# One group for the row tiles at the end of layer 0, and a new order in the set-up of layer 1

### What does this kernel compute?

```python
# layer 0: attention with relative positions, plus a global part
scores = (q @ k.T + einsum("bhqd,qkd->bhqk", q, rel_emb[dist])) / sqrt(8)
s = (gate * softmax(scores) @ v + (1 - gate) * global_attn) @ Wo.T + bo
x = x + s * silu(ffn0(xn))          # 8 experts, the two best by logit, one shared FFN
# layer 1: amplitudes and phases
xn = layernorm(x)
amp = softplus(xn @ W_amp.T)        # for q and k
phi = pi * tanh(xn @ W_phi.T)
amp = amp / sqrt(mean(amp * amp, head) + 1e-6)
scores = (q_cos @ k_cos.T + q_sin @ k_sin.T) / sqrt(8) * exp(score_log_scale)
s = softmax(causal(scores)) @ v @ Wo.T
weights, idx = top_k(softmax(xn @ gate_w.T), 2)
y = sum over chosen e of (silu(xs @ w1 + b1) @ w2 + b2) * (xs @ w3 + b3)   # xs = xn * weight
x = x + s * silu(y + shared_ffn(xn))
```

### What was edited?

The last group's maxima are reduced into PSUM and read from there, and the last subtraction moves from slot 36 to 33. The drain's rows are gated early and normalised as one group of four tiles. In layer 1's set-up the logarithms come ahead of the sines, the shared FFN's second half comes between the squares and the sines, and the second routing choice, the transposed weights and their spread over the partitions come later. In the load of the next batch each half's queries go ahead of its keys.

```diff
-X_GROUPS = (range(T - 1), range(T - 1, T))
-AT_SPREAD, AT_LAST = 33, 36
+AT_SPREAD, AT_LAST = 33, 33
+AT_WEIGHTS = 3
# SyncE: load_half, then layer 1
+                sp.wait_ge(de_out, due(de_out, c))
+                sp.dma_start(QR[0:ROWS, 8 * t:8 * t + 8, :], ...).then_inc(qr_in[t], 16)
                 sp.wait_ge(dk_out[t], due(dk_out[t], c))
                 ...KS[r:r + SLOTS * HD, t, :, :]... .then_inc(ks_in[t], 16)
-                sp.wait_ge(de_out, due(de_out, c))
-                sp.dma_start(QR[0:ROWS, 8 * t:8 * t + 8, :], ...).then_inc(qr_in[t], 16)
...
-                sp.wait_ge(wt_r, due(wt_r, b))
-                sp.dma_start(d_w.rearrange("e a s -> (e a) s"), WT[:, :]).then_inc(dw_out, 16)
-                sp.wait_ge(dw_out, due(dw_out, b))
-                spread(0)
-                spread(1)
                 ...parts1 written to d_c, and loaded to KL and QL...
-                for e in range(2, 4):
+                sp.wait_ge(wt_r, due(wt_r, b))
+                sp.dma_start(d_w.rearrange("e a s -> (e a) s"), WT[:, :]).then_inc(dw_out, 16)
+                sp.wait_ge(dw_out, due(dw_out, b))
+                for e in range(4):
                     spread(e)
# GpSimd
-                for n, tiles in enumerate(X_GROUPS):
-                    ...
-                    nc.gpsimd.tensor_tensor(rs[:, a:z], ve[:, a:z], half[:, a:z], ALU.pow).then_inc(rstd1, 1)
+                pool.wait_ge(var1, due(var1, b))
+                nc.gpsimd.tensor_tensor(rs[:, :], ve[:, :], half[:, :], ALU.pow).then_inc(rstd1, 1)
-                weighted(0)
-                weighted(1)
                 if not last:
                     for piece in range(2):
                         split_keys(b + 1, piece)
+                weighted(0)
+                weighted(1)
# TensorE
 def project(c):
-                    pe.wait_ge(wt_r, due(wt_r, c - 1))
+                    pe.wait_ge(lg_read1, due(lg_read1, c - 1))
...
-                pe.wait_ge(wm_r, due(wm_r, b))
-                for t in range(T):
-                    last = nc.tensor.transpose(PS[0:2 * E, B_PV, t * P:(t + 1) * P], WMK[:, t, :], w("ident"))
-                last.then_inc(wt_ps, 1)
                 ffn1_shared_out(b)
                 if more:
                     project(b + 1)
                     for s in range(TAIL_STEPS, FFN_STEPS):
                         ffn_one(b + 1, s)
+                        if s == TAIL_STEPS + AT_WEIGHTS:
+                            pe.wait_ge(qk_sb, due(qk_sb, b + 1))
+                            weights_turned(b)
+                else:
+                    weights_turned(b)
# ScalarE
-                act.wait_ge(tp_sb, due(tp_sb, b))
-                A(ATP, TP, ACT.Abs).then_inc(abs_r, 1)
...
                 shared1(0)
-                act.wait_ge(abs_r, due(abs_r, b))
-                A(SI, TP, ACT.Sin, scale=pi).then_inc(cos_r, 1)
-                A(CO, ATP, ACT.Sin, scale=-pi, bias=w("halfpi")).then_inc(cos_r, 1)
                 ...LNU = Ln(U1), both tiles...
-                for n, t in enumerate(ORDER1):
-                    act.wait_ge(amp_r, due(amp_r, b, n + 1))
-                    A(SQ[:, t, :], EX[:, t, :], ACT.Square).then_inc(sq_r, 1)
+                act.wait_ge(tp_sb, due(tp_sb, b))
+                A(ATP, TP, ACT.Abs).then_inc(abs_r, 1)
+                square(0)
+                shared1(1)
+                A(SI, TP, ACT.Sin, scale=pi).then_inc(cos_r, 1)
+                square(1)
+                act.wait_ge(abs_r, due(abs_r, b))
+                A(CO, ATP, ACT.Sin, scale=-pi, bias=w("halfpi")).then_inc(cos_r, 1)
                 ...Ln and Exp of the mean squares, parts of cos and sin...
-                shared1(1)
# VectorE, slots of layer 0
-                            V.tensor_reduce(M2[:, :], PS[0:H * G2, B_MISC, 0:P]..., AX.X, ALU.max)
+                            V.tensor_reduce(M2[:, :] if v < NU - 1 else PS[0:H * G2, B_S, 0:NQ], ...)
-                                                M2[:, None, :].to_broadcast([H * G2, H * G2, NQ]),
+                                                PS[0:H * G2, B_S, None, 0:NQ].to_broadcast([H * G2, H * G2, NQ]),
...
                     if i == AT_MIX:
-                        mix_and_stats(b, 0)
-                    if i == AT_MIX + 1:
-                        norm_group(b, 0)
-                    if i == AT_MIX + 3:
-                        xt_group(b, 0)
-                mix_and_stats(b, 1)
-                norm_group(b, 1)
-                xt_group(b, 1)
+                        gated(b, 0, T - 1)
+                    if i == AT_MIX + 2:
+                        mix_and_stats(b, 0, T - 1)
+                gated(b, T - 1, T)
+                mix_and_stats(b, T - 1, T)
+                norm_rows(b)
+                turn_rows(b)
# VectorE, set-up of layer 1
-                without(LG[:, :, :], OH1[:, :, :])
-                first_max(LG[:, :, :], m2[:, :], OH2[:, :, :])
-                ...WMK from OH1, OH2 and WM, then_inc(wm_r, 1)
                 ...EX times CO and SI into CS4...
+                shared_hh(1)
                 ...CS4 times RT...
-                dve.wait_ge(wt_ps, due(wt_ps, b))
-                V.tensor_copy(WT[:, :], PS[0:2 * E, B_PV, :]).then_inc(wt_r, 1)
                 ...rests and low parts...
-                shared_hh(1)
...
                 if more:
                     rests_of_setup(b + 1)
+                    second_choice()
                     for s in range(TAIL_STEPS, FFN_STEPS):
                         ffn_dve(b + 1, s)
...
+                        if s == TAIL_STEPS + AT_WEIGHTS:
+                            weights_copied()
+                else:
+                    second_choice()
+                    weights_copied()
```

More of the change, by code:

```diff
@@ L304, in program @@
             sem(n, T) for n in ("ctx_natural", "ctx_normed", "ctx_back_psum", "ctx_back", "attn_psum", "attn"))
-        var1, rstd1, xn1, xt_ps1, xt1 = (sem(n, 2) for n in ("var1", "rstd1", "xn1", "xt_psum1", "xt1"))
+        var1, rstd1, xn1, xt_ps1, xt1 = (sem(n) for n in ("var1", "rstd1", "xn1", "xt_psum1", "xt1"))
         v_ps1, lg_ps1, v_set1, lg_read1, abs_r, lge_r, lgx_r, wm_r, wt_ps, wt_r = (
@@ L371, in load_half @@
                     sp.wait_ge(s2_ps, due(s2_ps, c - 1, 24 * (t + 1)))
+                sp.wait_ge(de_out, due(de_out, c))
+                sp.dma_start(QR[0:ROWS, 8 * t:8 * t + 8, :], d_e[:, :, :, 8 * t:8 * t + 8, :].rearrange("t c d h s -> (t c d) h s")
+                             ).then_inc(qr_in[t], 16)
                 sp.wait_ge(dk_out[t], due(dk_out[t], c))
@@ L376, in load_half @@
                                  d_k[t, :, :, two * 8:two * 8 + 8, :].rearrange("c d a s -> (c d) a s")).then_inc(ks_in[t], 16)
-                sp.wait_ge(de_out, due(de_out, c))
-                sp.dma_start(QR[0:ROWS, 8 * t:8 * t + 8, :], d_e[:, :, :, 8 * t:8 * t + 8, :].rearrange("t c d h s -> (t c d) h s")
-                             ).then_inc(qr_in[t], 16)
             def rows_of(b):
@@ L598, in _, with transpose_rows @@
             pe.wait_ge(s_wa, 16)
-            def transpose_group(b, n):
-                pe.wait_ge(xn1, due(xn1, b, n + 1))
-                for t in X_GROUPS[n]:
+            def transpose_rows(b):
+                pe.wait_ge(xn1, due(xn1, b))
+                for t in range(T):
                     last = nc.tensor.transpose(bank(B_S + 2, P, t * P), XN[:, t, :], w("ident"))
@@ L814, in ffn1_shared, with weights_turned @@
                 mm(bank(B_U), w("tsw2", s * P, P), XT[:, :], start=True, stop=True).then_inc(hu1_ps, 1)
+            def weights_turned(b):
+                pe.wait_ge(wm_r, due(wm_r, b))
+                for t in range(T):
+                    last = nc.tensor.transpose(PS[0:2 * E, B_PV, t * P:(t + 1) * P], WMK[:, t, :], w("ident"))
+                last.then_inc(wt_ps, 1)
             def ffn1_shared_out(b):
@@ L985, in _ @@
                         global_part(b)
+                    if i == AT_SPREAD:
+                        spread_last_max(b)
                     for v in range(NU):
@@ L997, in _ @@
                             attn_out(b, c)
-                    if i == AT_SPREAD:
-                        spread_last_max(b)
-                    if i == AT_MIX + 3:
-                        transpose_group(b, 0)
-                transpose_group(b, 1)
+                transpose_rows(b)
                 pe.wait_ge(xt1, due(xt1, b))
@@ L1035, in _ @@
                         ffn_one(b + 1, s)
+                        if s == TAIL_STEPS + AT_WEIGHTS:
[3 more added lines that the diff above has]
+                    weights_turned(b)
+                if more:
                     ffn_out(b + 1, E)
@@ L1233, in expert_act, with square @@
                     A(C3[e % 2], bank(B_U), ACT.Identity, bias=w("b3", e, 1)).then_inc(c3_r, 1)
+                def square(n):
+                    act.wait_ge(amp_r, due(amp_r, b, n + 1))
+                    A(SQ[:, ORDER1[n], :], EX[:, ORDER1[n], :], ACT.Square).then_inc(sq_r, 1)
```

(42 more changed lines are left out.)

### What does the profiler show before the change?

One profiled execution on the slowest core, in us unless ns is written; L12 is line 12 of the kernel. 1 busy time (PEld: TensorE's weight loads), 2 busy tenths in 40 slices (PEclk: granted clock), 3 DMA queues, 4 the chain that ended last, 5 costly groups with the idle time before them and its releaser, 6 DMA issues.

```text
span 1128.3 us, 27570 instructions
## 1 busy us (share of the span) xinstructions
PE 859.1 (76%) x11828; PEld 553.6 (49%) x11848; DVE 705.0 (62%) x1299; ACT 578.5 (51%) x920; POOL 397.9 (35%) x247
## 2 busy tenths in 40 slices
PE   4988996679777897649977889757977778652966
PEld 2566774245346675316434677423633667420433
DVE  6557777556646778565843777766572478763651
ACT  2225774552354776453354487554345478542354
POOL 6103752033510754012811365203370077400720
PEclk8898997689998999669988799877998989675998
DMA  7901110098022211049204111008802221007400
GB/s 268 278 4 40 41 60 2 0 261 290 2 59 67 68 48 33 1 155 310 87 6 111 43 56 41 21 1 257 282 5 58 67 69 59 21 1 239 135 4 10
DMA packets 51641, 100.47 MB, mean 89 GB/s; under 512 B 5960, under 2 KB 39896, under 8 KB 47656
## 3 DMA queue, kind: packets, MB, share of 16 engines
q1 hardware_dynamic: 51520, 98.72, 29.2%
HBM read 68.85 MB, written 29.85 MB: 87 GB/s over the span
## 4 chain that ended last, share of the span: by engine, by line
PE 49%; DVE 22%; ACT 12%; DMA 6%; issue 6%; POOL 4%; SPq 1%; DVEq 0%; ACTq 0%; POOLq 0%
PE PS L675 6%; PE PS L655 5%; PE PS L660 5%; DVE R L1545 5%; POOL RG L541 3%; PE PS L912 3%; PE PS L742 3%; ACT RG L1282 3%; PE PS L863 3%; PE PS L845 3%; PE PS L830 2%; PE PS L777 2%; PE PS L735 2%; PE PS L835 2%; DMA QR<-d_e 2%
## 5 line engine op out<-in xcount | busy, mean ns | idle before, releaser
L541 POOL TENSOR_TENSOR RG<-RG,MB 128x1024 f32<-128x1024 f32 x84 | 199.1, 2402 | 146.7 <-DMA MB<-d_m 146.7
L1545 DVE TRANSPOSE_TENSOR_REDUCE R<-RG 128x32 f32<-128x1024 f32 x128 | 158.1, 1240 | 82.3 <-ACT RG L1179 79.9
L1179 ACT ACTIVATE RG<-PS 128x512 f32<-128x512 f32 x256 | 145.8, 600 | 100.7 <-PE PS L742 78.0
L1136 ACT ACTIVATE RG<-RG 128x1024 f32<-128x1024 f32 x128 | 135.5, 1062 | 30.2 <-POOL RG L541 19.7
L1708 DVE TENSOR_REDUCE M<-PS 128x1 f32<-128x512 f32 (+3 forms) x176 | 104.7, 637 | 58.0 <-PE PS L865 57.5
L1282 ACT ACTIVATE RG<-PS 128x384 f32<-128x384 f32 (+1 forms) x192 | 89.8, 543 | 55.5 <-PE PS L898 55.0
L777 PE MATMUL PS<-RG,VP 128*32 128x64 f32 x4096 | 92.9, 240 | 30.1 <-ACT RG L1136 29.4
L735 PE MATMUL PS<-QBD,KS 128*128 128x64 bf16 x2048 | 101.2, 198 | 12.8 <-DMA QR<-d_e 11.1
L742 PE MATMUL PS<-QR,ET 128*128 128x32 bf16 x2560 | 105.2, 194 | 0.5 <-issue 0.5
L735 PEld LDWEIGHTS PS<-QBD,KS 128*128 128x128 bf16 x2048 | 87.0, 102 | 35.9 <-issue 27.2
L777 PEld LDWEIGHTS PS<-RG,VP 128*32 128x32 f32 x4096 | 72.1, 122 | 61.1 <-ACT RG L1136 37.6
(11 more groups left out here) (257 smaller groups left out, 1539.7 us busy)
## 6 DMA issues: line engine op xcount, KB each, us to landing
MB<-d_m SPq DMA_DIRECT2D x28, 512.0 KB, 3.8
MB<-d_w SPq DMA_DIRECT2D x16, 512.0 KB, 4.4
RG<-d_w SPq DMA_DIRECT2D x16, 512.0 KB, 12.5
d_c<-RG SPq DMA_DIRECT2D x28, 256.0 KB, 4.7
KS<-d_k SPq DMA_DIRECT2D x16, 384.0 KB, 5.8
QR<-d_e SPq DMA_DIRECT2D x8, 768.0 KB, 8.3
KS<-d_c SPq DMA_DIRECT2D x8, 768.0 KB, 8.5
QR<-d_c SPq DMA_DIRECT2D x8, 768.0 KB, 9.2
```

The lines of the kernel that those rows point to most:

```text
L541: nc.gpsimd.tensor_tensor(tile, tile, MB[:, u % 2, :], ALU.subtract).then_inc(sub_pool, 1)
L1136: A(tile, tile, ACT.Exp, scale=1.0 / sqrt(HD)).then_inc(p_ready, 1)
L1179: A(tile[:, :, g * NQ:(g + 1) * NQ], bank(B_S + n % NSB).rearrange("p (h q) -> p h q", h=H), ACT.Copy).then_inc(sc_copied, 1)
L1545: V.tensor_reduce(R1[:, kb, :], tile.rearrange("p (a c) -> p a c", c=32), AX.X, ALU.max, apply_transpose=True).then_inc(red_done, 1)
```

### What were the times without the change?

| what | before |
|---|---|
| time, median of 3 runs (lowest to highest) | 1134.81 us (1134.55 to 1135.58) |
| profiled execution | 1131.02 us, span 1128.3 us |
| busy: PE, VectorE, ScalarE, GpSimd | 859.1, 705.0, 578.5, 397.9 us |
| chain that ended last | PE 49%, DVE 22%, ACT 12%, DMA 6%, issue 6%, POOL 4% |
| mean granted clock of PE | 0.882 |

### What was predicted before the run?

Bound, where the change acts, by two serial stretches per batch, layer 0's drain and layer 1's set-up, and by PE after them. Terms: -9 - 5 - 4.5 + 9 = -9.5 us, 1125 us, range 1114 to 1136.

### Did it help?

Change in run time: +1.8%.

The change made the kernel slower: 1156.06 us, median of 4 runs (1152.43 to 1158.57), against 1135.19 us before (1134.55 to 1138.22); ratio 1.018, 95% interval 1.0147 to 1.0212. So it is slower clear of the noise, by 1.5 to 2.1%. The profiled execution took 1152.43 us, its span is 1150.6 us (before 1128.3), mean granted clock 0.875 (before 0.882).

The account below looks back on a forecast made before the run.

Parts of the forecast that it names:

- the step that failed: Layer 1's set-up, PE's 10.9 us wait for the second shared FFN product: 1.5 us gained, three times, -4.5 us.
- 1.2 us off for later weights: Set-up term: later expert weights take part of the 2.7 us regained, leaving 1.5 us per batch.
- strongest way to the other side: Late weights hold expert 0 back by some 6 us in every batch: 1139 us; chance of slower 0.17.
- The 2.7 us that came back: Layer 1's set-up: of PE's 10.9 us wait for the second shared FFN product, about 2.7 us remain as gain.
- the scaled cosines 3 us later: Layer 1's set-up: sine between the two squares and two more table loads start scaled cosines some 3 us later.
- the twelve of the forecast: Next batch's FFN also waits for the second routing choice, counted as 12 small steps.
- expert 0 waiting for its weights in the first slot of layer 1: Last batch: all weight spreads follow the stacked loads, with a write before them, and expert 0 comes first: +9 us.
- queries loaded ahead of keys: Next batch's start: one 768 KB transfer leaves the first score's way; 3 us of 3.7, three times, -9 us.
- four row tiles as one group: Layer 0's drain: one 0.56 us POOL step and hops go, three operations move: 1.3 us, four times, -5 us.

### Why was the prediction wrong?

The forecast was 1125 us, 9.5 us faster, in a range of 1114 to 1136; the kernel took 1156.06 us, 20.9 us slower. Of the 32 us between the forecast and the growth of the traces' stretches, 17.7 lie in the first three batches' set-up and layer 1, 10.2 in the pipeline and drain, and 4.8 in the last batch's set-up and layer 1.

**The main cause.** The expert weights' write to DRAM and their spread over the partitions were moved behind the four 768 KB loads of layer 1's stacked queries and keys. With the write, the spreads, the making of the weights and GpSimd's first two inputs from them put back to their old places, and all the rest of the change kept, the kernel took 1117.79 us, by the ratio (0.9882) some 13 us less than before: the late weights cost some 34 us, give or take 8. With the weights computed early but still written and spread behind the loads, it took 1156.15 us. So their place behind the loads is what costs, not the time at which they are ready.

**The first three batches: the step that failed.** The set-up held 10.9 us in which PE stood for the second shared product. The forecast let 2.7 us of it come back per batch, took 1.2 us off for later weights, and booked -4.5 us in all. Those 1.2 us were all that it charged to layer 1's slots, the steps of its scores among which the experts run. The stretches show that the slots start 1.9 to 2.7 us sooner after the first phase product, but then take 4.8 to 7.7 us longer, so these batches cost 13.2 us (-6.5 in the set-up and tail, +19.7 in the slots). GpSimd stands for expert 4's weights (5.35 us in the first batch), an earlier expert's term waits behind that, and PE waits 4.7 us for the term. The spreads of experts 4 and 5 are issued behind the next batch's writes, and that whole queue moved back: they left at 272.84 us instead of 267.61, while their reader came sooner. The forecast weighed the first spreads only, and not those that stand behind the next batch's writes.

How long the slots take goes with how long after layer 1's first score product expert 4's spread is issued, in us for the first three batches:

| kernel | spread of expert 4 after the first score product | slots |
|---|---|---|
| before | 0.0, -0.8, -2.5 | 74.3, 77.1, 73.6 |
| before, with the weights alone moved late | 5.0, 2.9, 4.0 | 78.2, 75.6, 72.3 |
| the change, with the weights put back | 7.2, 4.8, 6.2 | 80.5, 78.3, 77.3 |
| the change | 8.3, 8.4, 7.4 | 81.5, 81.9, 81.3 |
| the change, with the weights computed early and spread late | 11.9, 11.8, 11.4 | 87.8, 88.1, 82.9 |

Neither half costs as much alone. With only the weights moved late on the kernel before, these slots grew by 1.1 us in all; the kernel took 1150.34 us, and 12.2 us of the growth lie in the last batch's slots. With the weights put back, the set-ups gave 13.5 us and the slots took back 11.1. An earlier reader that meets a later writer is what costs.

The forecast had named its strongest way to the other side: expert 0 held back by its weights in every batch, 1139 us, with a chance of only 0.17 for slower. The direction was that one, but in the first three batches it was expert 4 that came late and not expert 0, whose input was ready before the first slot.

**The 2.7 us that came back: right in part by luck.** Two errors met in it. The forecast had the scaled cosines 3 us later for two more table loads; they came 1.0 us later, counted from the first phase product. Ahead of them the trace has three loads of 1.28 us before the change and four after it: behind the silu, the sine needed none. Against that, the second routing choice (eight small steps in the trace, not the twelve of the forecast) held PE up to 3.6 us in the tail. With the choice and the weights put back, 3.8 to 5.1 us came back per batch.

**The last batch: right mechanism, too small.** The forecast gave +9 us for expert 0 waiting for its weights in the first slot of layer 1. PE waited 10.9 us there, and set-up and slots of that batch together grew by 13.8 us (2.5 and 11.3).

**The next batch's loads: right.** The forecast was -9 us for queries loaded ahead of keys. The stretch from the last exponential to the next first score fell from 8 to some 5 us, 7.9 us in all, and PE's wait for the query loads from 11.1 to 3.3 us. No run changes this alone, but every trace with the new order has 4.9 to 5.7 us in this stretch, and with the old order the kernel before, the late weights alone and the drain with the subtractions at slot 36 have 7.2 to 9.5.

**The drain: wrong sign.** The forecast was -5 us for four row tiles as one group. The drain's part alone, on the kernel before, took 1139.97 us, 5.1 us slower by the medians and 7.8 by the ratio. With only the last four subtractions put back from slot 33 to 36 it took 1129.33 us, 4.8 us faster than before. So what failed is a step that wasn't taken: the subtractions, moved forward, run as one block of 4.6 us in front of the third row tile's normalisation, for which PE waits 3.9 us. That move was in the diff, and the sum had no term for it. That the rest comes so close to the forecast's 5 us doesn't show its term right: the rest holds the maxima in PSUM and the early gating as well, and no run takes the group alone.

**What adds up.** By the stretches of the traces: -1.8 us before the first score, +5.2 in pipelines and drains, -6.5 and +2.5 in the set-ups, +19.7 and +11.3 in layer 1's slots, -7.9 in the transitions, 22.5 us of the 22.3 us by which the span grew (the rest is rounding). The parts alone don't simply add, since the lateness of the weights costs more when layer 1 starts sooner. GpSimd's own new order, experts 0 and 1 behind its work for the next batch, was put back together with the weights and not alone; in the trace it is not what costs, since GpSimd had that work done and then waited 8.15, 8.3 and 7.9 us for the first spread to land.

### What carries over to other kernels?

When a small transfer that an early consumer needs is moved behind large ones, count its wait from the end of their traffic, and count also every later transfer that the same issuing engine holds back. A stage made to start sooner is worth only what its latest input allows: list, for each of its first slots, which transfer or engine delivers last. On an engine that works in order, look at what stands directly behind an operation that is moved forward.

### What did the runs show of the hardware that was not expected?

A write of 32 KB to DRAM took 1.5 to 1.6 us ahead of the loads. Behind 3 MB of loads on the same queue it took 2.0 to 11.7 us: in three kernels and four batches each it landed 0.2 to 0.5 us after the last load, whenever it was issued. With the weights computed early it was issued at 243.94 us, the last load landed at 254.71 and the write at 255.22; in the change it was issued at 247.09 us, and the two landed at 254.82 and 254.98. Issued from ScalarE's queue while the loads were in flight, it landed 0.3 to 0.6 us before the last of them, 6.6 to 7.5 us after its issue, so the other queue hardly helped.

The multiply that spreads the last maxima took 2.1 to 3.2 us with both inputs in SBUF and GpSimd subtracting, and 1.21 us in all four batches with one input in PSUM, in three of them while GpSimd was subtracting as before. The Trainium skill, "SBUF — State Buffer", section "Who interferes with whom", tells that a VectorE instruction with two SBUF inputs contends with a GpSimd instruction that reads SBUF. The trace agrees: the slow one ended 1.1 us after GpSimd's (175.81 and 176.89 us), and the fast one ran inside GpSimd's. Before:

```profile
171.10 4.71 POOL L541 TENSOR_TENSOR RG<-RG,MB 128x1024 f32<-128x1024 f32 x2
```

```profile
173.89 3.00 DVE L1570 TENSOR_TENSOR MB<-M,WA 32x1024 f32<-32x1024 f32 x1
```

After:

```profile
167.24 7.02 POOL L538 TENSOR_TENSOR RG<-RG,MB 128x1024 f32<-128x1024 f32 x3 [4.15 <-DMA MB<-d_m]
```

```profile
172.30 1.21 DVE L1572 TENSOR_TENSOR MB<-PS,WA 32x1024 f32<-32x1024 f32 x1
```

A short stall has a tail in PE's clock. In the kernel after (stretch; its length; busy us and instructions of PE, PEld, DVE, ACT and POOL; granted clock; share and rate of the DMA engines):

```profile
270.00:278.00 8.00, 8.00 (x35) 3.98 (x34) 5.45 (x10) 3.32 (x5) 3.75 (x4) 1.00 1.09 293
278.00:284.00 6.00, 1.28 (x7) 0.43 (x6) 0.82 (x2) 0.80 (x2) 3.39 (x3) 0.88 0.87 342
284.00:288.00 4.00, 3.92 (x5) 1.48 (x6) 2.94 (x5) 0.13 (x1) 3.99 (x4) 0.50 0.00 0
```

After 4.7 us in which PE stood for an expert's term, it ran for 4 us at 0.50, the lower of its two levels (1.2 GHz), though it was busy the whole time; a pair of products there took 2.05 us instead of 1.08. The kernel before, which doesn't stand there, had 1.00 in the same stretch. By an estimate from these rows, 4 us of work at half the speed lose some 2 us; with the wait itself that is most of the 7.2 us by which this batch's slots grew.
